# One prologue for both parts of a two-layer kernel, and the loop's extra VectorE work in halves of 256 columns

**Profile.** How to read it: one execution, slowest core, us unless ns; L and a number is a source line. 1 busy time by engine, 2 the same in 40 slices (tenths; PEclk the granted TensorE clock), 3 DMA queues, 4 the chain that set the end, 5 groups by cost and what they waited for, 6 DMA issues and landing times. The chain is left out here.

```text
span 6515.6 us, 347077 instructions
## 1 busy us (share of the span) xinstructions
PE 5920.8 (91%) x146092; PEld 4845.5 (74%) x146092; DVE 4797.1 (74%) x26672; ACT 2574.9 (40%) x11278; POOL 232.7 (4%) x1036
## 2 busy tenths in 40 slices
PE   5999999999999999999999899999996999999999
PEld 4888888888888888888888888888883555555555
DVE  6777777777877777777778777777774675555667
ACT  1444444444444444444444444444442333333333
POOL 0000000000000000000000000000000000000000
PEclk6667676666767676767667666767667999999999
DMA  2000000000000000000000000000001111101011
GB/s 69 11 17 11 17 20 11 17 11 17 14 17 11 17 11 17 20 11 17 11 17 11 21 11 17 11 17 14 17 11 70 40 35 35 33 33 37 27 40 36
DMA packets 65446, 143.27 MB, mean 22 GB/s; under 512 B 7440, under 2 KB 7440, under 8 KB 63888
## 3 DMA queue, kind: packets, MB, share of 16 engines
q1 hardware_dynamic: 63888, 120.88, 5.9%
HBM read 87.04 MB, written 33.82 MB: 19 GB/s over the span
## 5 line engine op out<-in xcount | busy, mean ns | idle before, releaser
L565 PEld LDWEIGHTS psum<-mem,w1m_hi 128*128 128x128 f16 x32768 | 1781.0, 101 | 623.4 <-DVE mem L404 597.4
L565 PE MATMUL psum<-mem,w1m_hi 128*128 128x24 bf16 x32768 | 1888.8, 179 | 374.3 <-DVE mem L404 349.0
L565 PEld LDWEIGHTS psum<-hid,w2t_hi 128*128 128x128 f16 x32768 | 1808.0, 102 | 165.5 <-DVE hid L514 91.5
L565 PE MATMUL psum<-hid,w2t_hi 128*128 128x24 bf16 x32768 | 1913.5, 180 | 17.9 <-DVE hid L514 5.0
L565 PE MATMUL psum<-hid,w2t_lo 128*128 128x24 bf16 x32768 | 1894.6, 179 | 0.8 <-issue 0.5
L565 PE MATMUL psum<-mem,w1m_lo 128*128 128x24 bf16 x32768 | 1870.2, 178 | 0.0
L565 PEld LDWEIGHTS psum<-hid,w2t_lo 128*128 128x128 f16 x32768 | 1822.1, 102 | 1.1 <-issue 1.1
L565 PEld LDWEIGHTS psum<-mem,w1m_lo 128*128 128x128 f16 x32768 | 1797.1, 101 | 0.0
L344 ACT ACTIVATE hid<-pre_sum 128x16 f32<-128x16 f32 x4096 | 868.1, 216 | 1156.0 <-DVE pre_sum L507 1155.9
L514 DVE TENSOR_TENSOR hid<-hid 128x16 f32<-128x16 f32 x8192 | 1086.8, 170 | 149.7 <-DVE hid L514 11.0
L507 DVE TENSOR_REDUCE pre_sum<-psum 128x16 f32<-128x64 f32 x4096 | 879.0, 223 | 403.6 <-PE psum L565 403.6
(11 more groups left out here) (212 smaller groups left out, 6968.8 us busy)
## 6 DMA issues: line engine op xcount, KB each, us to landing
xa<-in_x SPq DMA_DIRECT2D x72, 256.0 KB, 4.1
rows_l<-x SPq DMA_DIRECT2D x9, 2048.0 KB, 9.8
xc<-in_x SPq DMA_DIRECT2D x68, 256.0 KB, 3.4
x<-xo SPq DMA_DIRECT2D x65, 256.0 KB, 2.9
xr<-x SPq DMA_DIRECT2D x64, 256.0 KB, 2.7
out<-o SPq DMA_DIRECT2D x64, 256.0 KB, 2.0
adj_sb<-in_adj SPq DMA_DIRECT2D x1, 4096.0 KB, 13.5
adj_m<-in_adj SPq DMA_DIRECT2D x1, 4096.0 KB, 22.2
```

The lines of the kernel that those rows point to most:

```text
L565: last = nc.tensor.matmul(banks[m // per][:, at:at + W], w[i][:, k, m * P:(m + 1) * P], parts[:, k, :, :], start=first and m % per == 0 an ...
```

**Timings so far.**

| what | value |
|---|---|
| median of three runs | 6519.73 us |
| the profiled execution, its own time | 6517.29 us |
| its span in the profile | 6515.6 us |
| PE, DVE, ACT busy | 5920.8, 4797.1, 2574.9 us |
| granted TensorE clock, mean | 0.751 |
| granted clock from 202 to 2400 us, from 5210 to 6515 us | 0.69, 0.99 |
| PE busy from 4920 to 5020 us, granted clock there | 53.46 us, 0.71 |
| L565 PEld, idle until DVE mem L404, in the loop | 597.4 us, 1016 times |
| rows_l from x1, one transfer of 2048 KB, issue to landing | 9.8 us |

**Reference program.**

```python
h = jnp.maximum(_layernorm(x), 0.0)              # tokens of layer 0
def step(memory, token):                         # 1024 steps, W1 = adj (1024x1024), W2 512x1024
    h = jnp.concatenate([token, memory], axis=-1)
    h = jax.nn.gelu(h @ W1.T + b1, approximate=False)
    proposed = h @ W2.T + b2
    g = jax.nn.sigmoid(proposed)
    memory = memory * (1.0 - g) + proposed * g
    return (memory, memory)
x = x + memories
h = jnp.maximum(_layernorm(x), 0.0)              # layer 1, per sequence, causal mask = adj
z_l, z_g, v = h @ W_lang.T, h @ W_grav.T, h @ W_V.T
A_l = relu(cosine(z_l, z_l)) * not_eye
A_g = exp(-dist2(z_g, z_g) / (2 * sigma * sigma)) * not_eye
K = w_l * row_stochastic(A_l * mask) + (1.0 - w_l) * row_stochastic(A_g * mask)
x = x + (K @ v) @ W_O.T
```

**Patch.** The block of the first prologue is gone. Its work, and the weight work of layer 1, now stand ahead of the loop in the block of the recurrence: 36 transposing jobs and four products, in four rotating banks, the high part on ScalarE and the low part on VectorE, with the second chunk's layer norm in between. TensorE does 24 transposes of the identity just before the loop. In the loop the work over 512 columns of L480 and L488 is in two halves of 256 columns in two consecutive steps, and the layer norm starts one step later. Layer 1 begins with the loads of its rows, in eight transfers, and its layer norm.

```diff
+        wT = [[sb(ctx, f"wT_{w}_{n}", [P, KD, D], F16) for n in ("hi", "lo")] for w in ("lang", "grav", "vo")]
...
+            w2_sb = pre[:, 1, :, :].rearrange("p (k a) t -> p k (a t)", k=KD)
+            raw_o = sb(tmp, "raw_o", [P, KD, D])
+            raw = [hist[:, :, :], xo[:, :, :], xc[:, :, :], raw_o[:, :, :]]
+            woT = adj_sb[:, :, :].rearrange("p m k -> p (m k)")[:, 0:KD * D].rearrange("p (k d) -> p k d", d=D)
+
+            TOKEN_JOBS, JOBS = 8, 24
+            jobs = ([("w1t", k, m) for k in range(KD) for m in (0, 4)]
+                    + [("w1m", k, m) for k in range(KD) for m in (0, 4)]
+                    + [("w2", k, 0) for k in range(KH)]
+                    + [("lang", k, 0) for k in range(KD)] + [("grav", k, 0) for k in range(KD)]
+                    + [("wo", k, 0) for k in range(KD)])
+            VO = len(jobs)
+            LATE = JOBS + 2 * KD
...
-            NORM_AT = 4
+            NORM_AT = 5
...
-                for first in range(2):
-                    sp.wait_ge(x_used, first * JT)
-                    for j in range(JT):
-                        sp.dma_start(xa[:, j, :], rows(x, first, j)).then_inc(x_in, 16)
+                for j in range(JT):
+                    sp.dma_start(xa[:, j, :], rows(x, 0, j)).then_inc(x_in, 16)
+                sp.dma_start(adj_sb[:, :, :], adj.rearrange("(m p) k -> p m k", p=P)).then_inc(adj_in, 16)
+                sp.dma_start(w2_sb, W2.rearrange("(m p) k -> p m k", p=P)).then_inc(w2_in, 16)
+                with nc.allow_non_contiguous_dma(reason="1536 words, once"):
+                    sp.dma_start(b1c[:, :], b1.rearrange("(m p) -> p m", p=P)).then_inc(bias_in, 16)
+                    sp.dma_start(b2c[:, :], b2.rearrange("(m p) -> p m", p=P)).then_inc(bias_in, 16)
+                sp.wait_ge(x_used, JT)
+                for j in range(JT):
+                    sp.dma_start(xa[:, j, :], rows(x, 1, j)).then_inc(x_in, 16)
+                for n, w in enumerate((W_lang, W_grav, W_V, W_O)):
+                    sp.dma_start(raw[n], w.rearrange("(m p) k -> p m k", p=P)).then_inc(raw_in, 16)
+                sp.wait_ge(wt_done, VO)
+                sp.wait_ge(vo_ps, KD)
                 for j in range(JT):
...
+                for n, (most, own) in enumerate(((TWO_W[:, 0:1], wmax[:, 0:1]), (TWO_W[:, 1:2], wmax[:, 1:2]),
+                                                 (wmax_all_g[:, 0:2], wmax_g[:, 0:2]),
+                                                 (wmax_all_g[:, 2:3], wmax_g[:, 2:3]))):
+                    pool.wait_ge(wmax_ready, (1, 2, 4, 5)[n])
+                    pool.partition_all_reduce(most, own, P, bass.bass_isa.ReduceOp.absmax).then_inc(wmax_all, 1)
...
+                for k in range(KD):
+                    take_tokens(0, k, tok[0], bank[2 + k])
+                act.wait_ge(scale_set, 1)
+                for n in range(TOKEN_JOBS):
+                    high_part(n)
+                act.wait_ge(scale_set, 2)
-                def take_tokens(n, k, into, ps):
-                    act.wait_ge(tok_ps_ready, n * KD + (k + 1))
-                    nc.scalar.activation(into[0][:, k, :], ps, ACT.Relu).then_inc(tok_hi_ready, 1)
-                for n in range(2):
-                    if n:
-                        act.wait_ge(fill_begun, 2 * FK)
-                    for k in range(KD):
-                        take_tokens(n, k, tok[n], bank[2 + k])
-                act.wait_ge(pre_ready, KH)
-                act.wait_ge(tok_ready, 2 * KD)
+                for m in range(KH):
+                    act.wait_ge(pre_ps_ready, m + 1)
+                    nc.scalar.activation(pre[:, 0, m, :], bank[2 + m % 4], ACT.Identity, bias=b1c[:, m:m + 1],
+                                         scale=s2).then_inc(pre_ready, 1)
+                    high_part(TOKEN_JOBS + 2 * m)
+                    high_part(TOKEN_JOBS + 2 * m + 1)
+                for k in range(KD):
+                    take_tokens(1, k, tok[1], bank[2 + k])
+                act.wait_ge(scale_set, 3)
+                for n in range(JOBS, LATE):
+                    high_part(n)
+                act.wait_ge(scale_set, 4)
+                for n in range(VO, VO + KD):
+                    (hi, lo), scale = job_parts(n)
...
+                def split_half(n, k, half, into):
+
+                    cols = slice(half * FW, half * FW + FW)
+                    count = n * KD + (k + 1 - 2 * KD)
+                    if half == 0:
+                        dve.wait_ge(tok_hi_ready, n * KD + (k + 1))
+                    else:
+                        dve.wait_ge(tok_half, count)
+                    nc.vector.scalar_tensor_tensor(into[1][:, k, cols], turn[:, cols], 0.0, into[0][:, k, cols],
+                                                   ALU.max, ALU.subtract).then_inc((tok_half, tok_ready)[half], 1)
+
+                def give_half(c, e, half):
                     j = ROWS_OF[e]
-                    dve.wait_ge(xc_in[j], (c + 1) * 16)
-                    dve.wait_ge(x1_out, c * (16 * JT) + (16 * e + DMA_START))
-                    dve.wait_ge(rows_ps_ready, c * JT + (e + 1))
-                    nc.vector.scalar_tensor_tensor(xo[:, j, :], turn, INV_S2, xc[:, j, :],
-                                                   ALU.mult, ALU.add).then_inc(xo_ready, 1)
+                    cols = slice(half * FW, half * FW + FW)
+                    if half == 0:
+                        dve.wait_ge(xc_in[j], (c + 1) * 16)
+                        dve.wait_ge(x1_out, c * (16 * JT) + (16 * e + DMA_START))
+                        dve.wait_ge(rows_ps_ready, c * JT + (e + 1))
+                    else:
+                        dve.wait_ge(xo_half, c * JT + (e + 1))
+                    nc.vector.scalar_tensor_tensor(xo[:, j, cols], turn[:, cols], INV_S2, xc[:, j, cols],
+                                                   ALU.mult, ALU.add).then_inc((xo_half, xo_ready)[half], 1)
...
                 layer_norm(0)
                 for k in range(KD):
                     split_tokens(0, k, tok[0], bank[2 + k])
-                for m in range(KH):
-                    dve.wait_ge(pre_ps_ready, m + 1)
-                    nc.vector.tensor_scalar(pre[:, 0, m, :], bank[2 + m % 4], S2, b1c[:, m:m + 1],
-                                            ALU.mult, ALU.add).then_inc(pre_ready, 1)
-                layer_norm(1)
+                dve.wait_ge(adj_in, 16)
+                largest(1, wmax[:, 0:1], adj_sb[:, :, :])
+                scales_begin(0)
+                powers(TWO_W[:, 0:1], S1, scl[:, 4:5])
+                dve.sem_inc(scale_set, 1)
+                for n in range(TOKEN_JOBS):
+                    low_part(n)
+                dve.wait_ge(w2_in, 16)
+                largest(2, wmax[:, 1:2], w2_sb)
+                scales_begin(1)
+                powers(TWO_W[:, 1:2], S2, INV_S2)
+                link(nc.vector.tensor_tensor(INV_S12, INV_S12, INV_S2, ALU.mult))
+                link(nc.vector.tensor_scalar(HALF_INV_S2, INV_S2, 0.5, None, ALU.mult))
+                link(nc.vector.tensor_tensor(S12, S1, S2, ALU.mult))
+                dve.wait_ge(bias_in, 32)
+                link(nc.vector.tensor_scalar(b1c[:, :], b1c[:, :], S12, None, ALU.mult))
+                dve.sem_inc(scale_set, 1)
+                pieces = norm_pieces(1)
+                for n in range(TOKEN_JOBS, JOBS):
+                    low_part(n)
+                    if n - TOKEN_JOBS < len(pieces):
+                        pieces[n - TOKEN_JOBS]()
                 for k in range(KD):
                     split_tokens(1, k, tok[1], bank[2 + k])
+                dve.wait_ge(raw_in, 64)
+                nc.vector.tensor_reduce(wmax_g[:, 0:1], raw[0], AX.XY, ALU.max,
+                                        apply_absolute_value=True).then_inc(wmax_ready, 1)
+                largest(3, wmax_g[:, 1:2], raw[1])
+                scales_begin(2)
+                powers(wmax_all_g[:, 0:2], sc[:, 0:2], isc[:, 0:2])
+                dve.sem_inc(scale_set, 1)
+                for n in range(JOBS, LATE):
+                    low_part(n)
+                for n in range(LATE, VO):
+                    dve.wait_ge(wt_ps_ready, n + 1)
+                    nc.vector.tensor_copy(woT[:, n - LATE, :], job_bank(n)).then_inc(wt_done, 1)
+                for k in range(KD):
+                    dve.wait_ge(wt_done, VO)
+                    nc.vector.tensor_scalar(p_ps[k // 2][:, k % 2, PARTS, :],
+                                            ones[:, 0:B], b2c[:, k:k + 1], S2, ALU.mult,
+                                            ALU.mult).then_inc(bias_slot, 1)
+                dve.wait_ge(vo_ps, KD)
+                largest(4, wmax_g[:, 2:3], psum[:, 2:6, :])
+                scales_begin(3)
+                powers(wmax_all_g[:, 2:3], sc[:, 2:3], isc[:, 2:3])
+                dve.sem_inc(scale_set, 1)
+                for n in range(VO, VO + KD):
+                    low_part(n)
...
                         for t, k in TOK_AT.items():
```

(186 more changed lines are left out.)

90 lines of the change are left out of this document (31 added, 59 removed).

**Estimate beforehand.** The prediction saw the ring of loop steps as sensitive, and time to save at the seam, the start and in the loop: 6520 - 62 - 6 - 18 = 6434 us, range 6412 to 6460 us.

**After the run.** The kernel now needs 1.6% less time.

The changed kernel took 6413.0 us (median of four runs, 6408.2 to 6422.11) beside 6520.16 us before: a ratio of 0.9839, 95% interval 0.9822 to 0.9856: faster, by 1.6%. Timed once more beside the later experiments it took 6414.17 us, ratio 0.9845 (0.9829 to 0.9862). The profiled execution has a span of 6408.5 us, 107.1 us less. PE, DVE and ACT are busy for 5891.2, 4790.4 and 2609.5 us, where they were 5920.8, 4797.1 and 2574.9: most of the 107.1 us is waiting that is gone, not work. The mean granted clock is 0.762 where it was 0.751; in the loop up to 2400 us it is 0.69 in both traces.

A forecast was written before the change was run, and what follows sets the result against it.

The forecast's parts named there:

- The seam: Between the layers: weight work moves ahead of the loop and statistics overlap eight row transfers; about 64 us saved, 62 taken.
- The start: Ahead of the loop: the new prologue has more work but overlaps it; first sums 6 us earlier, give or take 10.
- The chain in the forecast: Prologue estimate: W1 arrives near 19, scales at 43, products to 73, tokens to 77, layer 1's weights to 116 us.
- The loop: Steps with extra VectorE work: halves of about 0.4 us nearly fit the idle time of 0.46 to 0.48; gain 18 us.
- A whole piece: In the loop: a VectorE piece of 0.75 us overfills the idle time, costing about 0.2 us; 128 cost 26 us.
- the next term: In the loop: each half piece still costs 0.03 us, 8 us for 256 halves.
- The clock and the ring: In the loop: the other pieces and the clock of the ring stay as they are, no change in time.
- The strongest way to the other side: In the loop: each of 1024 steps grows by 0.1 us, giving back 102 us, about 6554 us; chance of slower 0.02.

**Why the forecast of 6434 us came within its range, and 21 us too high.**

The measured outcome has one main cause: the preparation of the weights of both layers now runs in one overlapped prologue, where it used to stand in two places, ahead of the recurrence and at the seam between the layers. It accounts for 77.8 of the 107.1 us between the profiled executions (12.4 at the start, 65.4 at the seam). A kernel with the merged first prologue but with layer 1's weight work still between the layers reached its first sums at 75.70 us, 47.5 us ahead of the kernel before, whose first sums come at 123.20. Layer 1's weight work then takes back 35.1 us ahead of the loop (first sums at 110.77) and frees 64.7 us between the layers, the new order of mask and layer norm included; that kernel took 6460.97 us beside 6414 for the changed one. So merging the first prologue is worth 47.5 us and moving layer 1's work 29.6. At the seam VectorE had waited 17.37 us for the weights, 6.68 for the mask and 16.16 for the product of W_V and W_O, and formed twelve high parts of 0.74 us itself; ahead of the loop the first two waits are gone, the third is 13.20, and the high parts are ScalarE's. How the 29.6 us divide among these no run shows. The second cause is the halves, the loop's extra VectorE pieces of 512 columns cut in two: with whole pieces put back alone the kernel took 6437.58 us, and its loop 20.6 us more.

The forecast named these three places, and each gain came out larger than forecast: by 3.4 us at the seam, 6.4 at the start and 7.3 in the loop, and 4.0 came from a stretch that it had left out. The errors all lie on one side and add up to the 21 us. The measured 6413.0 us is only 1 us above the lower end of the range, 6412; that it fell inside was luck, as two of the four executions lie below it (6408.2 and 6411.34).

- **The seam, forecast at 62 us: right in kind, too small.** The forecast had the statistics of layer 1's first layer norm end 77.7 us after the last history rows (the last addition of memories to x in the recurrence) before and about 13 after. They end 12.6 us after. Its subtraction gave 64 and it took 62; the stretch measured 65.4. That the statistics would overlap a load in eight transfers was right too: with one transfer they end 5.6 us later.
- **The start, forecast at 6 us: measured 12.4.** The chain in the forecast put W2's scales at 43, the end of the first layer's weights at 73, tokens at 77, the last product and scale at 116. They came at 45.4, 70.9, 73.2 and 109.3. It began later than forecast: VectorE took the largest value of W1 at 22.19 us, after the first tokens, and not at 19. From W2's scales to the end of the first layer's weights it took 25.5 us and not 30; the tokens' low parts took 2.47 us in a row, where the forecast counted 4 after the weights; the product of W_V and W_O took 14 us from the last copy, not 16. The order of the chain was right, most of its links were too long, and the range given (6, give or take 10) held it. In a second execution of the changed kernel the first sums came 2.8 us earlier, so that the 12.4 is sure to about 3 us.
- **The loop, forecast at 18 us: measured 25.3, of which the halves are 20.6.** A whole piece was priced at 0.2 us from one step with history rows (a block of memories added to x), whose own rows give 4.83 - 4.58 = 0.25. Those pieces cost 0.24 to 0.27 us each, the token pieces (the second fp16 part of a token block), which hold VectorE for 0.61 us in place of 0.67 and start without a wait, only 0.04 to 0.15; the mean is 0.16 (20.6 / 128). That the 0.2 lies near the mean is luck: the forecast did not look at a token piece. What was mis-sized most is the next term: 0.03 us left over for each half, 8 us in all. A step with a second half is 0.01 us longer, as a mean over the eight places, than the same step without work in the kernel with whole pieces, so next to nothing is left over. Next starts show why: a whole piece of history rows holds VectorE for 0.67 us (2460.42 to 2461.09 in the kernel before) and a half for 0.41 (2435.12 to 2435.53 in the changed one), and the wait for TensorE that stood there was 0.46 to 0.48. The other 4.7 us are not the halves' (4779.9 us before against 4775.2 with whole pieces put back); 2 of them are the seven returns of the loop (to the top of its body, once in 128 steps), 53.3 us before and 51.4 there. The rest is less than the 3.9 us by which the loops of two executions of the changed kernel differ, and stays open.
- **The clock and the ring (the chain of TensorE, VectorE and ScalarE work that each step waits for), forecast as unchanged: so they were** in the steps without extra work, 4.57 to 4.66 us in both traces, at a granted clock of 0.69 up to 2400 us in both. The strongest way to the other side, 0.1 us on each step, did not happen.
- **Not forecast at all: the 24 transposes of the identity that TensorE does just before the loop.** The forecast gave them nothing. Without them the kernel took 6424.23 us, and each of the loop's seven returns about 3 us more, 71.0 us in place of 50.8 to 52.1. Moved to an idle stretch far ahead, they kept the kernel at 6413.98 us. So it is not their work just before the loop that counts; what is left is that they move the loop's place in TensorE's code. The kernel before had 53.3 us in its returns without them, so they only hold off a loss that the new, longer prologue would have brought, and add 2.5 us to the gain at most.
- **Left open:** the 4.0 us by which the rest of layer 1 became shorter. The same stretch took 15.5 us more than in the changed kernel's first trace in a profiled execution of a kernel with the same layer 1 (the one with the transposes moved), so it says nothing on the change.

The Trainium skill, Perfetto Trace Analysis, section Optimizing Scalar/DVE Operations, says that where VectorE is not saturated but causes bubbles on other engines, breaking up instructions may let work finish sooner, and that each operation pays a fixed overhead. The trace agrees on both: VectorE is 75% busy, two halves of 0.48 us report 0.21 us more than one whole of 0.75, and the loop is 20.6 us shorter with them all the same.

**What to carry to other kernels.**

Work beside a tight ring is to be cut to the length of the idle time it goes into, measured from start to next start; two pieces that fit (0.41 us into 0.46 to 0.48) cost less than one of 0.67 us that overhangs by 0.2, even where their sum is longer. Preparation for a later stage belongs ahead of time if it can overlap there, but it is paid in both places: here it cost 35 us in one to free 65 in the other, and only a run with that part alone put back shows both numbers. When the code ahead of a long loop changes, look at the step across the loop's return: 24 transposes fewer ahead of the loop made it about 3 us longer, each of the seven times it is taken.

**What the runs showed of the hardware.**

A return to the top of the long loop body costs TensorE about 3 us in which it waits for nothing the profile shows (2.95 us in the changed kernel), and with 24 transposes fewer ahead of the loop a second gap of 2.74 us follows 0.7 us after the first. The seven steps across a return take 71.0 us together against 50.8, 51.9 and 52.1 in three traces with the same code and the transposes, early or late. A kernel with the transposes but without layer 1's weight work ahead of the loop had 55.9 us, the kernel before, without either, 53.3.

Between the two gaps TensorE runs 19 matmuls. The DMA queue q8, of kind "instruction", moves one packet of 0.02 MB in the first gap (3.31 us) and one in the second (2.74 us). In the changed kernel, too, it moves one in the gap and another just after it, but TensorE does not stop for the second.

The Trainium skill, Runtime: NRT & Kernel Launch, section Instruction fetch mechanics, says that instructions are fetched in blocks and in sequence, and that a taken branch whose target is outside the present window forces a fetch of the target before execution goes on. The first gap agrees with it: 2.95 us long, with a packet of instructions in it. That the second gap is the wait for the next block, which the shifted code reaches after 19 matmuls and before it has landed, is a reading; the packet in that gap speaks for it, but the records do not say which instructions a packet holds or for which engine.
